# Layer-norm work of a token tower's front moved from GpSimd and ScalarE to VectorE, with a new order of stages

## Chip, cores, metric
One Trainium2 chip, one core. The metric is device microseconds (us) of one execution. PE is TensorE, DVE is VectorE, ACT is ScalarE, POOL is GpSimd, SP is SyncE.

## The reference, cut to what matters
16 sequences of 128 tokens, width 128. Each token is embedded, normalised, convolved with a gate, normalised, sent through a spiking attention, normalised again, and routed to 2 of 16 experts.

```
x  = emb[ids] + pos;  x = layer_norm(x, g1, b1)                     # norm 0
y  = conv(x, conv_w) + conv_b;  a, g = split(y);  glu = a * sigmoid(g)
h  = layer_norm(glu + x, g2, b2)                                    # norm 1
n  = layernorm(h)                                                   # norm 2
q, k, v = spikes(n @ Wq.T, n @ Wk.T, n @ Wv.T)                      # 0 or 1
h  = h + (causal(q k^T) > 0.1) @ v
n  = layernorm(h)                                                   # norm 3
out = h + n + sum over the 2 best of 16 experts of weight * (gelu(n @ W1 + b1) @ W2 + b2)
```

## The kernel before
**Tiling.** The sequences go in four groups (g = 0 to 3) of four (s = 0 to 3); a group's tile is 128 partitions (tokens) x 512. "stats1.2" below is stage stats1 of group 2.

**Front.** Each engine is one in-order queue, and engines meet by semaphores. The order inside a queue is written out by hand: `STAGES` gives each stage a start time per group, and `front()` runs an engine's stages sorted by these numbers. The numbers decide the order alone; nothing waits for a clock. A group goes: x0 (PE looks the embedding up into `bank[0]`), norm 0, xhatT (PE turns it), x1T (ACT evacuates it), conva and convg (PE, 12 matmul passes of 512 columns), a and tanh (ACT), glu (DVE), z (PE turns back into `bank[1]`), norm 1, h0, norm 2, xaT, qk and v (PE), spikes (DVE), score, mask, attn, h1out, norm 3, xfT, logits (PE), choose (DVE picks two experts), rank (PE), slot (DVE computes the rows), scatter.

**A norm.** `layer_stats` on DVE: four `bn_stats` (L580), four `bn_aggr` (L583). `rsqrt` on POOL: four small instructions (L247 to L250), among them the power -0.5 (L249). `normalise` on ACT: four activations of 128x128 (L461). For norm 1, POOL then multiplies by g2 (`scale_g2`, L405) and DVE adds b2 (`make_h0`, L609).

**Scatter.** POOL writes the normalised rows of each sequence to the experts' slots in DRAM: `scatter_rows`, two indirect DMAs per sequence, 32 in all (L415). They wait for `slots_ready` (DVE, L678) and share POOL's queue with `rsqrt` and `scale_g2`. SP loads the experts' first tile only when all 32 have landed (`sp.wait_ge(rows_out, 16 * TOPK * SEQS)`, L322).

**Experts and end.** 48 tiles: PE L963, L976, L986; ACT L523, L533; DVE L751 (copies W1) and L756; POOL L430 (48 scatters of results). Then the results are read back and summed (L544, L765, L773, L441).

**Banks.** x0 of a group waits for x1T of the group before (`bank[0]`); logits waits for slot of the group before (`bank[7]`).

Of the kernel before, what the change touches and what calls it, by code (L numbers as in the profile page):

```python
# [34 lines left out]
def tower_kernel(nc, x, emb, pos, g1, b1, conv_w, conv_b, g2, b2, Wq, Wk, Wv, Wr, br, W1, fb1, W2, fb2, out):  # L35
# [26 lines left out]
    with ExitStack() as ctx:  # L62
# [153 lines left out]
        STAGES = dict(weights=(9.0, 9.1, 9.2, 9.3), x0=(6.0, 17.4, 32.6, 48.8), stats0=(8.3, 19.7, 34.9, 52.1), rsqrt0=(9.8, 21.2, 36.4, 53.6),  # L216
                      ln0=(11.2, 23.2, 38.2, 55.3), xhatT=(13.0, 25.4, 40.9, 57.1), x1T=(13.7, 26.2, 41.7, 58.1),
                      conva=(14.7, 27.1, 45.7, 59.8), a=(17.5, 30.1, 48.6, 62.7), convg=(19.6, 29.8, 42.9, 62.5),
                      tanh=(22.5, 32.7, 45.8, 65.4), glu=(23.3, 33.6, 49.6, 66.5), z=(24.7, 38.3, 54.5, 71.5),
                      stats1=(25.5, 39.1, 56.0, 73.0), rsqrt1=(27.0, 40.6, 57.5, 75.4), ln1=(28.3, 42.5, 58.9, 76.8),  # L220
                      scale=(30.3, 44.4, 60.9, 79.2), h0=(31.4, 45.6, 62.6, 81.5), stats2=(32.2, 46.4, 63.4, 82.3),
                      rsqrt2=(33.6, 47.8, 64.8, 83.9), ln2=(35.0, 49.3, 66.2, 85.7), xaT=(36.8, 51.1, 68.0, 87.5),
                      xaTout=(37.6, 51.8, 68.8, 88.6), qk=(39.0, 52.6, 69.5, 89.3),
                      spikes_qk=(41.1, 54.7, 71.6, 92.1), v=(41.5, 57.7, 74.9, 91.3), score=(42.6, 56.2, 73.1, 93.6),
                      spikes_v=(42.7, 58.8, 77.8, 93.4), mask=(43.4, 57.3, 74.3, 94.1),
# [789 lines left out]
```

## Time and profile before

| | us |
|---|---|
| median of 3 runs (lowest, highest) | 220.07 (217.99, 221.53) |
| the profiled execution | 218.44 |
| its span, first to last instruction | 216.7 |
| front, to the end of the last scatter L415 | 128.4 |
| experts and end | the rest |

The page gives each engine's busy time and the chain of work that ended last; the timeline gives the start, the duration and what an instruction waited for. Busy time is an average over stages with different limits, so the front is read by its timeline.

### The profile page before, as it was taken

The page shows a single profiled execution, that of the slowest core. Times are in us where ns is not written, and L with a number is a line of the kernel's source. Part 1 is how long each engine was busy: PE and PEld are TensorE (multiplying, and loading weights), DVE is VectorE, ACT ScalarE, POOL GpSimd, SP SyncE. Part 2 cuts the span into 40 slices and gives each one's busy share as a digit, 9 for nine tenths or more (in the row PEclk, how much of TensorE's full clock was granted, in tenths as well). Part 3 has the DMA queues.
Part 4 walks back from the last instruction along what each step waited for, and adds up shares of the span by engine and source line. Part 5 has one row for each costly group of instructions (what it writes and reads, how often), then busy time and mean ns, then how long its engine had stood idle before and what let it go on. Part 6 is the DMA issues. An engine that isn't in the chain of part 4 may idle for free.

```text
span 216.7 us, 3389 instructions
## 1 busy us (share of the span) xinstructions
PE 144.9 (67%) x769; PEld 99.8 (46%) x769; DVE 94.1 (43%) x376; ACT 86.1 (40%) x252; POOL 120.6 (56%) x183
## 2 busy tenths in 40 slices
PE   3939589899878870099061673999999999940000
PEld 1624244464453360064040322987877899940000
DVE  2400425446947586208408932334554323220174
ACT  2041343544483622170050031666555687820330
POOL 6210344443653477877776750377777777777160
PEclk9999969679999797557955596799999999996555
DMA  1799200000000010001111542233434332000576
GB/s 41 207 385 393 109 0 3 3 0 2 0 0 0 0 51 28 25 25 50 50 37 38 174 130 50 74 109 108 124 113 112 109 100 66 18 18 12 170 218 194
DMA packets 23179, 18.11 MB, mean 84 GB/s; under 512 B 3249, under 2 KB 20971, under 8 KB 23032
## 3 DMA queue, kind: packets, MB, share of 16 engines
q1 hardware_dynamic: 19448, 13.08, 20.7%
q0 software_dynamic: 2560, 4.27, 5.8%
q10 hardware_dynamic: 1152, 0.54, 0.9%
q8 instruction: 7, 0.11, 0.2%
q14 instruction: 12, 0.10, 0.2%
HBM read 11.42 MB, written 7.51 MB: 87 GB/s over the span
## 4 chain that ended last, share of the span: by engine, by line
PE 47%; POOL 20%; DVE 10%; issue 9%; DMA 6%; ACT 5%; SPq 1%; DVEq 0%; POOLq 0%; ACTq 0%
PE bank L986 12%; PE bank L976 10%; PE bank L848 8%; POOL slots L415 7%; POOL rs_work L249 5%; POOL parts L430 3%; PE bank L963 3%; DMA work_b<-parts 2%; PE bank L915 2%; PE bank L817 2%; DVE stats L580 2%; ACT work_b L461 2%; DVE work_c L773 2%; PE bank L878 2%; PE bank L879 2%
## 5 line engine op out<-in xcount | busy, mean ns | idle before, releaser
L430 POOL DMA_INDIRECT parts<-work_a,xt x48 | 47.2, 983 | 24.5 <-DVE work_a L756 14.1
L415 POOL DMA_INDIRECT slots<-stage,slot_of x32 | 32.6, 1020 | 11.9 <-issue 10.0
L533 ACT ACTIVATE act_hT<-bank,tile_b 128x128 f32<-128x128 f32 x96 | 30.1, 364 | 19.3 <-PE bank L976 19.3
L986 PE MATMUL bank<-w_sb,act_hT 128*128 (+1 forms) x192 | 32.3, 292 | 1.2 <-ACT act_hT L533 0.2
L756 DVE TENSOR_TENSOR work_a<-bank,fb_bc 128x128 f32<-128x128 f32 x48 | 14.0, 292 | 34.6 <-PE bank L986 33.7
L986 PEld LDWEIGHTS bank<-w_sb,act_hT 128*128 128x128 f32 x192 | 25.6, 193 | 7.1 <-issue 6.7
L848 PE MATMUL bank<-x1T,convw_sb 128*128 128x512 f32 x48 | 25.3, 681 | 1.8 <-ACT x1T L472 1.8
L247 POOL TENSOR_SCALAR rs_work<-mean_var 128x4 f32<-128x4 f32 x16 | 3.8, 234 | 36.8 <-DVE mean_var L583 36.3
L976 PE MATMUL bank<-xtT,tile_w 128*128 128x128 f32 x128 | 20.9, 288 | 0.3 <-issue 0.3
L976 PEld LDWEIGHTS bank<-xtT,tile_w 128*128 128x128 f32 x128 | 18.1, 205 | 0.5 <-issue 0.5
L249 POOL TENSOR_TENSOR rs_work<-rs_work,minus_half 128x4 f32<-128x4 f32 x16 | 16.6, 1038 | 1.3
L963 PE MATMUL bank<-ident,xt 128*128 128x128 f32 x48 | 13.8, 287 | 4.7 <-DMA xt<-slots 4.7
L848 PEld LDWEIGHTS bank<-x1T,convw_sb 128*128 128x128 f32 x48 | 10.0, 217 | 13.9 <-issue 12.7
L461 ACT ACTIVATE stage<-h,rs_work 128x128 f32<-128x128 f32 x16 | 6.6, 482 | 23.8 <-POOL rs_work L250 23.8
L817 PE MATMUL bank<-ident,stage 128*128 128x128 f32 x16 | 5.4, 405 | 15.5 <-ACT stage L461 15.3
L461 ACT ACTIVATE work_b<-bank,rs_work 128x128 f32<-128x128 f32 x32 | 12.1, 462 | 8.3 <-POOL rs_work L250 8.3
L523 ACT ACTIVATE xtT<-bank 128x128 f32<-128x128 f32 x48 | 13.3, 278 | 4.8 <-PE bank L963 4.8
L580 DVE BATCH_NORM_STATS2 stats<-bank 128x6 f32<-128x128 f32 x32 | 7.1, 284 | 16.9 <-PE bank L828 13.8
L751 DVE COPY tile_w<-w_sb 128x256 f32 x32 | 11.8, 367 | 5.0 <-PE bank L976 2.7
L817 PEld LDWEIGHTS bank<-ident,stage 128*128 128x128 f32 x16 | 2.8, 178 | 17.8 <-ACT stage L461 17.8
L976 PE MATMUL bank<-xtT,w_sb 128*128 128x128 f32 x64 | 9.8, 275 | 0.0
L963 PEld LDWEIGHTS bank<-ident,xt 128*128 128x128 f32 x48 | 7.2, 149 | 5.5 <-DMA xt<-slots 5.5
(142 smaller groups left out, 229.9 us busy)
## 6 DMA issues: line engine op xcount, KB each, us to landing
xt<-slots SPq DMA_DIRECT2D x48, 66.0 KB, 1.9
w_sb<-in_L_ffn_W_dram SPq DMA_DIRECT2D x1, 2048.0 KB, 8.8
fb_bc<-in_L_ffn_b_dram SPq DMA_DIRECT2D x1, 1024.0 KB, 5.3
work_b<-parts SPq DMA_DIRECT2D x4, 256.0 KB, 3.8
work_a<-parts SPq DMA_DIRECT2D x4, 256.0 KB, 5.2
out_dram<-work_c SPq DMA_DIRECT2D x4, 256.0 KB, 2.2
parts<-work_a,xt POOLq DMA_INDIRECT x48, 2.3
slots<-zero_rows SPq DMA_DIRECT2D x9, 66.0 KB, 5.1
```

Source lines behind the costliest of these rows:

```text
L249: link(pool.tensor_tensor(rstd, v, minus_half[:], ALU.pow))
L415: pool.indirect_dma_start(out=slots, out_offset=bass.IndirectOffsetOnAxis(ap=slot_of[:, g, k, s:s + 1].bitcast(U32), axis=0), in_=stage[:, ...
L430: pool.indirect_dma_start(out=parts, out_offset=bass.IndirectOffsetOnAxis(ap=xt[:, u, ROW_PLACE:ROW_PLACE + 1].bitcast(U32), axis=0), in_= ...
L461: act.activation(dst[s], src[s], ACT.Identity, scale=rs_work[:, 8, at, s:s + 1], bias=rs_work[:, 9, at, s:s + 1]).then_inc(normed[which], 1)
L523: act.activation(xtT[:, j % HB, :], bank[j % XB][:, 0:P], ACT.Copy).then_inc(t_xT, 1)
L533: last = act.activation(act_hT[:, b, c, :], bank[2 + b][:, c * P:(c + 1) * P], ACT.Gelu, bias=tile_b1[:, c, j:j + 1])
L756: dve.tensor_tensor(y_sb[:, u, :], bank[5 + b][:, 0:D], flat(fb2_bc[:, expert_of(j), :]), ALU.add).then_inc(t_y, 1)
L817: last = pe.transpose(blocks(dst, s), src[s], ident[:])
L848: last = pe.matmul(by_seq(acc[:]), convw_sb[:, w, half * D:(half + 1) * D], x1T[:, g, :, w:w + L], start=(w == 0), stop=(w == TAPS - 1))
L963: pe.transpose(bank[j % XB][:, 0:P], xt[:, u, 0:D], ident[:]).then_inc(t_xT_psum, 1)
L976: last = pe.matmul(bank[2 + b][:, c * P:(c + 1) * P], w1[:, c * P:(c + 1) * P], xtT[:, b, :], start=True, stop=True)
L986: last = pe.matmul(bank[5 + j % 2][:, 0:D], act_hT[:, b, c, :], flat(w2_sb[:, expert_of(j), c, :]), start=(c == 0), stop=(c == 1))
```

## The change
1. Statistics: `bn_stats` keeps the figures of even and odd elements apart, so one instruction reads two sequences interleaved (256 elements) and gives both. Two of them replace four `bn_stats` and four `bn_aggr`; one small `tensor_scalar` makes variance + eps.
2. POOL keeps only the power; `scale_g2` and three of `rsqrt`'s four instructions go.
3. Norms 1, 2 and 3 are applied on DVE: norm 1 by (z - mean) * g2 (`centre_z`, beside the power) and then * rstd + b2 (`make_h0`); norms 2 and 3 by one `tensor_scalar` per sequence. Norm 0 stays on ACT, with its shift made on DVE.
4. `STAGES` has new numbers, so every queue has a new order. On PE, x0.1 stands ahead of conva.0, x0.2 ahead of z.0, x0.3 ahead of v.0, and xhatT.3, convg.3, conva.3 ahead of xfT.0; on POOL the scatters are mixed with the powers in another order.

The queues after the change, from the new numbers:

```
PE   x0.0 weights xhatT.0 x0.1 conva.0 convg.0 xhatT.1 x0.2 z.0 conva.1 convg.1 xhatT.2 xaT.0 x0.3 v.0 z.1 qk.0
     conva.2 convg.2 score.0 xaT.1 xhatT.3 attn.0 z.2 convg.3 conva.3 xfT.0 qk.1 logits.0 xaT.2 v.1 z.3 rank.0 ...
DVE  ... mask.0 glu.2 h1out.0 stats3.0 stats1.2 centre.2 ln3.0 h0.2 stats2.2 glu.3 ln2.2 spikes_qk.1 choose.0
     spikes_v.1 slot.0 mask.1 stats1.3 h1out.1 stats3.1 centre.3 spikes_qk.2 ln3.1 mask.2 h0.3 stats2.3 choose.1
     spikes_v.2 slot.1 ln2.3 h1out.2 stats3.2 ln3.2 spikes_qk.3 mask.3 choose.2 spikes_v.3 slot.2 h1out.3 ...
POOL ... pow3.0 pow1.2 pow2.2 scatter3.0 scatter2.0 pow3.1 pow1.3 scatter0.0 scatter1.0 pow2.3 scatter0.1 pow3.2
     scatter2.1 scatter3.1 scatter1.1 scatter1.2 pow3.3 scatter2.2 scatter0.2 scatter3.2 and the four of group 3
```

```diff
-        def rsqrt(pool, link, mark, at):
-            var, mean = mean_var[:, at, :, 1], mean_var[:, at, :, 0]
-            v, minus, rstd, shift = (rs_work[:, i, at, :] for i in (0, 1, 8, 9))
-            mark(pool.tensor_scalar(minus, mean, -1.0, None, ALU.mult))
-            link(pool.tensor_scalar(v, var, LN_EPS, None, ALU.add))
-            link(pool.tensor_tensor(rstd, v, minus_half[:], ALU.pow))
-            return pool.tensor_tensor(shift, minus, rstd, ALU.mult)
...
+                    pool.wait_ge(stats_ready[which], g + 1)
+                    pool.tensor_tensor(rstd[:, at, :], var_eps[:, at, :], minus_half[:], ALU.pow).then_inc(ln_ready[which], 1)
...
             def layer_stats(g, which, src):
-                made = [mark(dve.bn_stats(stats[:, which, g, s, :], blocks(src, s))) for s in range(GS)]
-                for s in range(GS):
-                    dve.wait_ge(dve_chain, made[s])
-                    last = dve.bn_aggr(mean_var[:, which * GROUPS + g, s, :], stats[:, which, g, s, :])
-                last.then_inc(stats_ready[which], 1)
+                for s in range(0, GS, 2):
+                    last = dve.bn_stats(stats[:, at, s:s + 2, :].rearrange("p s v -> p (s v)"),
+                                        src[:, s * D:(s + 2) * D].rearrange("p (s d) -> p d s", d=D))
+                link(last)
+                dve.tensor_scalar(var_eps[:, at, :], stats[:, at, :, 2], 1.0 / D, LN_EPS, ALU.mult,
+                                  ALU.add).then_inc(stats_ready[which], 1)
...
+            def normalise(g, which, src, dst):
+                dve.wait_ge(ln_ready[which], g + 1)
+                for s in range(GS):
+                    dve.tensor_scalar(dst[s], src[s], mean_of(which, g, s), rstd_of(which, g, s), ALU.subtract,
+                                      ALU.mult).then_inc(normed[which], 1)
...
+            def shift_x0(g):
+                dve.wait_ge(ln_ready[0], g + 1)
+                dve.scalar_tensor_tensor(out=shift0[:, g, :], in0=stats[:, g, :, 1], scalar=-1.0, in1=rstd[:, g, :],
+                                         op0=ALU.mult, op1=ALU.mult).then_inc(shift_ready, 1)
...
+            def centre_z(g):
+                made = [mark(dve.scalar_tensor_tensor(
+                    out=blocks(work["centred"][:, g, :], s), in0=blocks(bank[1], s), scalar=mean_of(1, g, s), in1=g2_bc[:],
+                    op0=ALU.subtract, op1=ALU.mult)) for s in range(GS)]
...
             def make_h0(g):
-                dve.wait_ge(scaled_ready, g + 1)
-                dve.tensor_tensor(by_seq(h0[:, g, :]), by_seq(work["scaled"][:, g, :]),
-                                  b2_bc[:].unsqueeze(1).broadcast_to([P, GS, D]), ALU.add).then_inc(h0_ready, 1)
+                dve.wait_ge(ln_ready[1], g + 1)
+                for s in range(GS):
+                    dve.wait_ge(dve_chain, centred_at[g][s])
+                    last = dve.scalar_tensor_tensor(
+                        out=blocks(h0[:, g, :], s), in0=blocks(work["centred"][:, g, :], s), scalar=rstd_of(1, g, s),
+                        in1=b2_bc[:], op0=ALU.mult, op1=ALU.add)
+                last.then_inc(h0_ready, 1)
```

## Rows read from the trace of the kernel before
**Rows 1.** The page: busy time by engine, and the chain that ended last.
```profile
PE 144.9 (67%) x769; PEld 99.8 (46%) x769; DVE 94.1 (43%) x376; ACT 86.1 (40%) x252; POOL 120.6 (56%) x183
...
PE 47%; POOL 20%; DVE 10%; issue 9%; DMA 6%; ACT 5%; SPq 1%; DVEq 0%; POOLq 0%; ACTq 0%
```
**Rows 2.** Timeline, end of the front: start us, us, engine, line [idle before <-releaser].
```profile
116.83 0.17 DVE L678 CAST slot_of<-slot_f 128x8 int32<-128x8 f32 x1
...
117.78 0.96 POOL L415 DMA_INDIRECT slots<-stage,slot_of  x1 [0.93 <-DVE slot_of L678]
...
127.44 0.96 POOL L415 DMA_INDIRECT slots<-stage,slot_of  x1 [0.30 <-issue]
```
**Rows 3.** Timeline, from slot.2 to slot.3.
```profile
103.72 0.17 DVE L678 CAST slot_of<-slot_f 128x8 int32<-128x8 f32 x1
...
105.93 0.96 POOL L415 DMA_INDIRECT slots<-stage,slot_of  x1 [0.30 <-issue]
106.97 0.23 POOL L247 TENSOR_SCALAR rs_work<-mean_var 128x4 f32<-128x4 f32 x1
...
108.94 1.65 ACT L461 ACTIVATE stage<-h,rs_work 128x128 f32<-128x128 f32 x4 [12.46 <-POOL rs_work L250]
109.43 1.10 POOL L415 DMA_INDIRECT slots<-stage,slot_of  x1 [0.52 <-issue]
...
113.73 0.23 DVE L650 TENSOR_TENSOR logits<-bank,br_bc 128x64 f32<-128x64 f32 x1 [8.06 <-PE bank L915]
...
115.89 0.21 DVE L668 TENSOR_TENSOR chosen_sum<-group_sum,chosen_sum 128x16 bf16<-128x16 f32 x1
```
**Rows 4.** Timeline, PE between conv.3 and rank.0, and slot.0.
```profile
63.55 5.40 PE L848 MATMUL bank<-x1T,convw_sb 128*128 128x512 f32 x12
...
69.10 0.20 PE L923 MATMUL bank<-region_b,ones_row_b 1*128 1x64 bf16 x1
...
72.81 0.17 DVE L678 CAST slot_of<-slot_f 128x8 int32<-128x8 f32 x1
```
**Rows 5.** Groups by line, shapes kept apart: busy us, mean ns | idle before.
```profile
L249 POOL TENSOR_TENSOR rs_work<-rs_work,minus_half 128x4 f32<-128x4 f32 x16 | 16.6, 1038 | 1.3
...
L751 DVE COPY tile_w<-w_sb 128x256 f32 x32 | 11.8, 367 | 5.0 <-PE bank L976 2.7 <-issue 2.3
...
L580 DVE BATCH_NORM_STATS2 stats<-h 128x6 f32<-128x128 f32 x32 | 7.0, 280 | 0.2
...
L773 DVE SCALAR_TENSOR_TENSOR work_c<-work_a,w_top,work_d 128x128 f32<-128x128 f32 x16 | 4.9, 380 | 0.0
...
L667 DVE TENSOR_REDUCE group_sum<-chosen_b 128x16 f32<-128x64 bf16 x4 | 1.0, 261 | 0.1
...
L730 DVE TENSOR_REDUCE w_work<-exps 128x16 f32<-128x256 f32 x1 | 0.4, 420 | 2.8 <-ACT top_exps L518 2.8
```
**Rows 6.** Timeline, PE: conv at the lower and the higher clock, and a lookup.
```profile
15.21 4.61 PE L848 MATMUL bank<-x1T,convw_sb 128*128 128x512 f32 x6 [0.96 <-ACT x1T L472]
...
20.61 1.15 PE L828 MATMUL bank<-emb_sb,onehot 16*128 16x128 f32 x8
...
46.84 5.37 PE L848 MATMUL bank<-x1T,convw_sb 128*128 128x512 f32 x12
```
**Rows 7.** Timeline: a scatter beside a DVE sum; a W1 copy inside a scatter.
```profile
86.44 0.69 DVE L609 TENSOR_TENSOR h<-work_c,b_bc 128x512 f32<-128x512 f32 x1 [1.98 <-POOL work_c L405]
86.58 1.44 POOL L415 DMA_INDIRECT slots<-stage,slot_of  x1 [0.17 <-issue]
...
141.17 0.98 POOL L430 DMA_INDIRECT parts<-work_a,xt  x1 [0.31 <-issue]
...
141.69 0.28 DVE L751 COPY tile_w<-w_sb 128x256 f32 x1
```
**Rows 8.** Windows: us; busy us of PE, PEld, DVE, ACT, POOL; granted clock; DMA share; GB/s.
```profile
21.00:37.00 16.00, 12.90 (x38) 6.01 (x38) 5.96 (x28) 5.74 (x12) 6.51 (x14) 0.89 0.14 55
37.00:54.00 17.00, 15.87 (x60) 9.07 (x59) 9.25 (x34) 8.36 (x20) 6.87 (x15) 0.80 0.01 1
```

More of the change, by code:

```diff
@@ L210, in by_seq @@
             return ap.rearrange("p (s n) -> p s n", n=n)
[L216 to L225, printed above, removed]
-                      attn=(48.4, 65.3, 78.6, 95.0), h1out=(48.9, 65.8, 79.4, 95.6), stats3=(50.9, 67.7, 80.2, 96.4),
-                      rsqrt3=(52.3, 69.1, 82.7, 98.3), ln3=(53.6, 70.5, 84.1, 99.7), xfT=(55.4, 72.3, 85.9, 101.5),
-                      xfTout=(56.9, 73.0, 87.4, 102.2), copy=(57.5, 72.3, 88.0, 101.5),
-                      logits=(58.7, 73.8, 88.1, 103.0), choose=(59.9, 75.0, 89.4, 104.2),
-                      rank=(65.6, 77.9, 92.3, 107.1), slot=(69.0, 78.7, 94.9, 107.8),
-                      scatter2=(70.3, 85.1, 104.6, 108.7), scatter1=(72.9, 87.7, 95.8, 113.8),
-                      scatter0=(76.6, 90.2, 99.5, 116.4), scatter3=(92.8, 80.2, 102.1, 111.3))
@@ L420, in _ @@
             scatter_of = {f"scatter{s}": partial(scatter_rows, s) for s in range(GS)}
-            front(rsqrt0=scale_and_shift(0), rsqrt1=scale_and_shift(1), rsqrt2=scale_and_shift(2),
-                  rsqrt3=scale_and_shift(3), scale=scale_g2, **scatter_of)
+            front(pow0=power(0), pow1=power(1), pow2=power(2), pow3=power(3), **scatter_of)
             last_place = pool.to_reg(TOPK * T - 1)
@@ L505, in evacuate_xfT @@
                 act.activation(work["xfT"][:, g, :], bank[6][:], ACT.Copy).then_inc(xfT_ready, 1)
-            front(weights=weights, ln0=norm_x0, x1T=evacuate_x1T, tanh=gate_tanh, a=gate_a, ln1=norm_z,
-                  ln2=norm_h0, xaTout=evacuate_xaT, ln3=norm_h1, copy=copy_rows,
-                  xfTout=evacuate_xfT)
+            front(weights=weights, ln0=norm_x0, x1T=evacuate_x1T, tanh=gate_tanh, a=gate_a, xaTout=evacuate_xaT,
+                  copy=copy_rows, xfTout=evacuate_xfT)
             act.wait_ge(count_ready, 1)
@@ L614, in stats_h0, with norm_h0, norm_h1 @@
                 layer_stats(g, 2, h0[:, g, :])
+            def norm_h0(g):
+                normalise(g, 2, parts_of(h0, g), parts_of(work["xa"], g))
+            def norm_h1(g):
+                normalise(g, 3, parts_of(h1, g), [stage[:, 0, g, s, 0:D] for s in range(GS)])
             def spikes_qk(g):
@@ L679, in slots_of @@
                                 slot_f[:, g, :]).then_inc(slots_ready, 1)
-            front(stats0=stats_x0, glu=glu, stats1=stats_z, h0=make_h0, stats2=stats_h0, spikes_qk=spikes_qk,
-                  spikes_v=spikes_v, mask=route_mask, h1out=make_h1, stats3=stats_h1, choose=choose, slot=slots_of)
+            front(stats0=stats_x0, shift0=shift_x0, glu=glu, stats1=stats_z, centre=centre_z, h0=make_h0, stats2=stats_h0,
+                  ln2=norm_h0, spikes_qk=spikes_qk, spikes_v=spikes_v, mask=route_mask, h1out=make_h1, stats3=stats_h1,
+                  ln3=norm_h1, choose=choose, slot=slots_of)
             dve.wait_ge(count_psum, 1)
@@ L723, in _ @@
             dve.wait_ge(h1_ready, GROUPS)
+            dve.wait_ge(normed[3], GS * GROUPS)
             for g in range(GROUPS):
```

84 lines of the change are left out of this document (44 added, 40 removed).

## Prediction
> **What bounds the kernel now.** The page comes first. PE is busy for two thirds of the span, and nearly half of the chain that ended last is PE's [rows 1]. But the expert tiles are untouched by this change and hold a good part of that, so neither share prices the change. What it touches ends with the last scatter, so the timeline there comes second: slot.3 (group 3's slots) is ready at 117.0, POOL starts group 3's eight scatters 0.78 later and ends them at 128.4, 10.6 us after the first began [rows 2]. SP's first tile load waits for all 32. So the change is worth what it moves the end of this queue, and everything behind it shifts along.
>
> Third, the step from slot.2 (103.9) to slot.3 (117.0), 13.1 us, shows what the late front consists of [rows 3]. Two scatters stand ahead of rsqrt3.3 on POOL, so its first instruction starts only at 106.97; four POOL instructions take until 108.9; ACT normalises in 1.65; turn, evacuation and logits take from 110.6 to 113.7; choose takes 2.4 and slot 0.9. The reader should see a latency chain that crosses POOL twice, no full engine. Fourth, the start of the scatters: rank.0 stands behind 5.4 us of conv.3 on PE, so slot.0 comes only at 73.0 [rows 4].
>
> **The prices.** One 256-element reduce takes 0.42, a 128-element `bn_stats` 0.28, a tiny DVE operation 0.2 or a little less [rows 3, 5]. Two interleaved `bn_stats` and the small one come to 0.35 + 0.42 + 0.2, so 1.0 per norm, against 1.2 now. An interleaved read by `bn_stats` does not stand in the trace. Below: nothing extra, as the contiguous reduce. Above: the 64-element strided reduce took 0.261; if all of that went by elements, 256 would take 1.04. I take the lower end, because 0.261 lies near the fixed cost that two points show (256 elements 0.42, a tiny one 0.2), and keep the other for the range. A power takes 1.04 [rows 5], 1.1 with its semaphores; three POOL instructions that went with it fall, 0.85 of the 1.97 between 106.97 and 108.94 [rows 3].
>
> `centre_z` and `make_h0` are four scalar_tensor_tensor each: 16 of that form took 4.9 us, so 1.2 for four [rows 5]. Centring runs beside the power. Norm 2 or 3 is four `tensor_scalar` of 128 elements, a form the trace lacks at this size. At most they cost as the above, 1.2; at least 0.8, since a 256-element copy takes 0.28 where the reduce takes 0.42 [rows 5, 7]. I take 1.0, between, against 1.65 on ACT. The 0.2 of shift0 adds to DVE and stands in norm 0's path; it takes back a quarter of what norm 0's shorter POOL step gives. Every 512-column DVE operation is 0.7 [rows 7].
>
> **The new order up to slot.0.** x1T.0 comes as now, near 15.0 (shift0.0 stands behind the three `find_rows` on DVE, so norm 0 of group 0 gains 0.2 at most). A conv pair costs 5.4 on PE at the higher granted clock and a half pair 4.6 at the lower [rows 6]; x0 is two such passes (0.9) and a lookup (1.15), so 2.0, or 4.0 at the lower clock; four turns half a lookup, 0.6; v 1.1; qk four passes, 1.8. PE: 15.0 + x0.1 4.0 + conv.0 5.4 + turn 0.6 = 25.0; x1T.1 behind tanh.0 on ACT, 0.9 of waiting: 25.9; x0.2 2.0 + z.0 0.6 = 28.5. From here DVE leads: stats0.2 first, stats1.0 by 29.9, power 1.2 beside centre.0, h0.0 by 32.2, shift and stats2.0 by 33.4, power by 34.6, norm 2 by 35.7. PE meanwhile does conv.1, then from 35.9 x0.3 2.0, v.0 1.1, z.1 0.6, qk.0 1.8, conv.2 5.4, to 46.8. On DVE stats1.1, centre.1 and both spikes_qk.0 end at 43.1; h0.1, shift, stats2.1, power and norm 2 add 4.6: 47.7. Here mask.0 starts.
>
> Now DVE is never idle until slot.0: mask.0, glu.2, h1out.0, glu.3, spikes_qk.1, spikes_v.1 are nine 0.7 (6.3); three stats 3.0; centre.2 and h0.2 2.4; ln3.0 and ln2.2 2.0; choose.0 2.4 and slot.0 0.9. Sum 17.0: slot.0 at 64.7, 8.3 earlier than now. PE's conv.3 is done by 57, out of rank.0's way.
>
> **From slot.0 to the end.** A hop between slots is scatter lag 0.78, power 1.1, ln3 1.0, then 3.1 to choose, 2.4 and 0.9 [rows 3], which is 9.3, plus the scatters ahead of the power at 1.26 each (0.96 busy and 0.30 between). Hop 0 to 1 has four (5.0) and spikes_v.2 (0.7): 15.0. Hop 1 to 2 has two and spikes_v.3: 12.5. Hop 2 to 3: 11.8, where 13.1 stands now. slot.3 comes at 104.0 and the last eight scatters could start at 104.8. POOL's own queue must allow it: 64.7 + 0.8 + 24 scatters 30.2 + five powers 5.5 + four changes from powers to scatters (0.52 idle and 0.14 in the longer first one, 0.66 [rows 3]) 2.6 + about 0.5 for slot.2 = 104.3. Two limits half a microsecond apart, so a gain on one alone is soon stopped by the other. With 10.6 for the eight: 115.4, against 128.4, 13.0 earlier.
>
> Two things take back. *Clock:* in 21 to 54 the granted clock averaged 0.89 and 0.80 [rows 8]; between the levels 2.4 and 1.2 GHz that is 3.5 + 6.8 = 10.3 us at the lower. My sum prices all of PE after 19 at the higher. New gaps (near 25, 35, 47) are about 1 us each; I take one spell of 4 us at the lower level, 2.0. *Port:* a DVE sum with two SBUF inputs ran into a scatter and it took 1.44 in place of 0.96 [rows 7], 0.5 a time; h0.3 meets scatters once: 0.5. The W1 copies lie among scatters and average 0.367 where an undisturbed one takes 0.28 [rows 5, 7], 0.09 each; the 16 `tensor_scalar` of ln3.1, ln2.3, ln3.2 and ln3.3 so cost about 1.0 more. Together 3.5. The gain is 9.5.
>
> A copy that began in the middle of a scatter (141.69, inside 141.17 to 142.15) still took 0.28 [rows 7]. By the Trainium skill, "SBUF — State Buffer", section "Who interferes with whom", a VectorE instruction in a two-port mode, which fp32 `tensor_scalar` between SBUF tensors can enter, and a GpSimd instruction take the shared ports exclusively, and the loser waits for the whole instruction. By the row the port costs 1.0 here, by that rule 7.9 (the third rival). The trace agrees in part: some copies are stretched, that one is not.
>
> The change puts POOL waits into DVE's queue. The dearest is ln3.1: pow3.1 stands behind four scatters, and behind ln3.1 queue mask.2 and h0.3, for which PE's attn.2 and xaT.3 wait; the 15.0 of hop 0 to 1 holds this wait, and h0.3 still comes near 75, where it is 86.4 now [rows 7], so group 3 does not set the hops.
>
> ACT's freed time (three norms) is worth nothing by itself, as ACT waits for others in the front; ACT's remaining evacuations come ready sooner. No DMA changes. SP's loads and the zero fills hang on slot.3 and the last scatter and move along.
>
> **Sum.** The profiled execution took 218.44, 1.6 below the median 220.07. 218.44 - 9.5 = 208.9; against the median, 220.07 - 9.5 = **210.6**, which I give. This case's own range is 206 to 214.
>
> **Rivals.**
> 1. *More gain.* The clock stays up and the port costs nothing: 220.07 - 13.0 = 207, a little less with 0.8 for a norm. For: gaps are short. Against: [rows 8]. 0.10.
> 2. *DVE becomes dearer.* The interleaved read costs twice per element. From 128 to 256 elements the rows differ by 0.14; doubling gives 0.28 per instruction, 0.56 per norm; nine norms stand on the path (three up to mask.0, three in the DVE stretch, three in the hops): 5.0. 210.6 + 5.0 = 215.6. For: DVE is full before slot.0. Against: the strided reduce is cheap. 0.18.
> 3. *The ports lock.* Of each of the four norms beside scatters two operations find a scatter running (the first two fit in the 0.52 before it) and wait 0.98 each: 7.9 in place of the 1.0 counted: 217.5, hardly faster. For: 1.44 at 86.58. Against: 0.28 at 141.69. 0.13.
> 4. *Slower: the clock.* PE's new order is thinner between 21 and 54, with ACT and POOL steps replaced by DVE's, and PE is granted the lower level throughout. 33 us at half rate do 16.5 us of work less: 210.6 + 16.5 - 2.0 = 225. It decides from 9.5 us lost, so 19 us at the lower level beyond my 4, more than twice the 10.3 of now. Against: the gaps are about as long as now's. 0.07.
>
> My forecast has 0.52. That the change doesn't do what it says is covered: if POOL's floor were the old one, its 32 scatters would still start 8 us sooner.
>
> **Chances.** A measurement of this kernel can tell about 2% from no change, so faster means below 215.7. Forecast, rival 1 and half of rival 2: 0.71. Within 2%: the other half and rival 3, 0.22. Slower: rival 4, 0.07. The range is 205.5 to 218: below, rival 1 with the cheapest norms (1.5 more); above, it takes in rivals 2 and 3.
>
> **What would show it.** slot.0 near 65 and its first scatter within 1 us; DVE without idle time from mask.0 to slot.0; stats at 1.0; slots 15, 12.5 and 12 apart; POOL without a hole over 1 us from 65 on; the last scatter's end near 119. It is wrong if `bn_stats` takes over 0.6, if `tensor_scalar` beside scatters takes about 1, if the granted clock between 21 and 54 lies near 0.5, or if slot.0 comes after 70: then the DVE order, not POOL, sets the front.

## The result, and the profile after

The changed kernel takes 206.53 us (median of 10 runs, 205.31 to 208.53); the kernel before took 220.00 beside it (10 runs, 217.99 to 222.81). The medians differ by 13.5 us. The ratio is 0.9412, 95% interval 0.9377 to 0.9446, which is 12.9 us of 220. Ratios here leave out slow executions, those more than 1.5% above the fastest of the same kernel, of which the kernel before has more. Forecast were 9.5 less, 210.6, with a range of 205.5 to 218.

| us | before | after |
|---|---|---|
| median of the runs | 220.00 | 206.53 |
| profiled execution, and its span | 218.44, 216.7 | 207.72, 206.0 |
| mask.0 starts | 47.43 | 50.55 |
| slot.0 / slot.1 / slot.2 / slot.3 ready | 72.98 / 82.68 / 103.89 / 117.00 | 66.46 / 81.43 / 93.74 / 105.52 |
| end of the last scatter | 128.40 | 116.37 |

The two profiled executions differ by 10.7, not 13.5: that of before lies 1.6 below its median, that of after 1.2 above. What follows accounts for these two executions.

The page after, busy time and chain [rows 1 before]:

```profile
PE 145.4 (71%) x769; PEld 100.2 (49%) x769; DVE 103.4 (50%) x360; ACT 66.9 (32%) x204; POOL 102.7 (50%) x127
...
PE 50%; DVE 17%; POOL 10%; issue 8%; DMA 7%; ACT 5%; SPq 1%; POOLq 1%; DVEq 0%; ACTq 0%
```

POOL lost 18 us of work and ACT 19, DVE gained 9, and POOL's share of the chain halved. The busy shares alone would not have said by how much the end moves: that is on the timeline after [rows 2, 3, 4, 6, 7 before], in order of time:

```profile
18.82 7.87 PE L849 MATMUL bank<-x1T,convw_sb 128*128 128x512 f32 x12
...
30.90 6.87 PE L849 MATMUL bank<-x1T,convw_sb 128*128 128x512 f32 x12
...
44.51 5.31 PE L849 MATMUL bank<-x1T,convw_sb 128*128 128x512 f32 x12
...
50.55 0.69 DVE L627 SCALAR_TENSOR_TENSOR routed<-bank,causal 128x512 bf16<-128x512 f32 x1
...
64.69 0.20 PE L924 MATMUL bank<-region_b,ones_row_b 1*128 1x64 bf16 x1 [1.20 <-DVE chosen_b L661]
...
66.29 0.17 DVE L677 CAST slot_of<-slot_f 128x8 int32<-128x8 f32 x1
...
81.26 0.17 DVE L677 CAST slot_of<-slot_f 128x8 int32<-128x8 f32 x1
...
84.64 1.04 POOL L380 TENSOR_TENSOR rstd<-var_eps,minus_half 128x4 f32<-128x4 f32 x1
...
93.57 0.17 DVE L677 CAST slot_of<-slot_f 128x8 int32<-128x8 f32 x1
...
94.52 0.95 POOL L387 DMA_INDIRECT slots<-stage,slot_of  x1 [1.25 <-DVE slot_of L677]
...
97.83 1.28 DVE L553 TENSOR_SCALAR stage<-h,stats,rstd 128x128 f32<-128x128 f32 x4 [2.38 <-POOL rstd L380]
97.99 1.09 POOL L387 DMA_INDIRECT slots<-stage,slot_of  x1 [0.20 <-issue]
...
100.32 1.89 PE L916 MATMUL bank<-wr_sb,work_d 128*128 128x16 f32 x8 [0.69 <-ACT work_d L461]
...
105.35 0.17 DVE L677 CAST slot_of<-slot_f 128x8 int32<-128x8 f32 x1
...
106.30 0.96 POOL L387 DMA_INDIRECT slots<-stage,slot_of  x1 [0.91 <-DVE slot_of L677]
...
115.42 0.95 POOL L387 DMA_INDIRECT slots<-stage,slot_of  x1 [0.30 <-issue]
...
121.04 0.33 PE L964 MATMUL bank<-ident,xt 128*128 128x128 f32 x1 [2.57 <-DMA xt<-slots]
```

To be seen, from top to bottom: conv.0 and conv.1 partly at half rate (7.87 and 6.87, where conv.2 takes 5.31); mask.0 at 50.55; rank.0 no longer behind a conv on PE, it waits 1.20 for DVE's chosen_b instead [rows 4 before]; one power and one norm where before stood four POOL instructions and ACT's 1.65 [rows 3 before]; eight scatters from 106.30 to 116.37, still waiting 0.91 for slot.3. The front ends 12.0 earlier. Behind it this execution takes 1.3 longer than that of before (91.4 against 90.0). The two repeats below take 89.4 and 90.4 there, so the 1.3 is a difference between executions and not a cost of the change.

The 12.0 do not grow evenly. mask.0 comes 3.1 later than before, slot.0 6.5 earlier, slot.1 only 1.2 earlier, slot.2 10.1, slot.3 11.5. The largest step, 8.9, lies between slot.1 and slot.2 (21.2 before, 12.3 after). The kernel before, there:

```profile
82.51 0.17 DVE L678 CAST slot_of<-slot_f 128x8 int32<-128x8 f32 x1
...
84.10 0.36 DVE L583 BATCH_NORM_AGGREGATE mean_var<-stats 128x2 f32<-128x6 f32 x4
...
89.35 0.24 POOL L247 TENSOR_SCALAR rs_work<-mean_var 128x4 f32<-128x4 f32 x1
...
97.46 0.23 DVE L650 TENSOR_TENSOR logits<-bank,br_bc 128x64 f32<-128x64 f32 x1 [9.14 <-PE bank L915]
```

The statistics of norm 3 of group 2 were ready at 84.46, but POOL came to its rsqrt only at 89.35, 4.9 later: a scatter, `scale_g2` and two more scatters stood ahead in its queue. After the change they are ready at 84.05 and the power starts at 84.64. This wait gives 4.3 of the 8.9. The shorter power and norm give 1.3, the way from the norm to choose 1.4, and from choose to the slots, where rank.2 stood behind qk.3 and v.3 on PE, 2.8; the statistics themselves come 0.8 later after slot.1. So POOL's queue is read directly here, as the place where operations and order meet.

The prices, as groups by line (busy us, mean ns | idle before) [rows 5 before]:

```profile
L387 POOL DMA_INDIRECT slots<-stage,slot_of x32 | 31.8, 995 | 19.1 <-DVE slot_of L677 10.9 <-issue 8.2
L380 POOL TENSOR_TENSOR rstd<-var_eps,minus_half 128x4 f32<-128x4 f32 x16 | 16.3, 1026 | 44.8 <-DVE var_eps L541 44.7
L538 DVE BATCH_NORM_STATS2 stats<-h 128x6 f32<-128x256 f32 x16 | 6.1, 423 | 0.2
L538 DVE BATCH_NORM_STATS2 stats<-bank 128x6 f32<-128x256 f32 x16 | 6.1, 421 | 14.1 <-PE bank L829 14.1
L553 DVE TENSOR_SCALAR stage<-h,stats,rstd 128x128 f32<-128x128 f32 x16 | 4.8, 364 | 4.8 <-POOL rstd L380 4.8
...
L591 DVE SCALAR_TENSOR_TENSOR work_b<-bank,stats,g_bc 128x128 f32<-128x128 f32 x16 | 4.5, 344 | 0.0
L553 DVE TENSOR_SCALAR work_a<-h,stats,rstd 128x128 f32<-128x128 f32 x16 | 4.5, 343 | 2.2 <-POOL rstd L380 2.2
```

The interleaved read takes 0.42 for 256 elements, from PSUM as from SBUF, what the contiguous reduce of that size took [rows 5 before]; a contiguous `bn_stats` of 256 stands in no trace here. The norms on DVE take 0.343, beside scatters 0.364.

And the windows (columns as in [rows 8]):

```profile
21.00:37.00 16.00, 14.99 (x39) 7.07 (x39) 6.86 (x23) 5.31 (x12) 3.04 (x4) 0.89 0.15 60
37.00:54.00 17.00, 15.58 (x71) 8.88 (x70) 13.18 (x37) 6.19 (x12) 3.02 (x3) 1.00 0.00 1
...
92.00:106.00 14.00, 5.13 (x29) 3.62 (x29) 7.70 (x35) 1.13 (x2) 9.80 (x11) 0.50 0.14 45
...
31.00:33.00 2.00, 2.00 (x4) 0.92 (x4) 1.93 (x9) 0.00 (x0) 0.71 (x1) 0.50 0.00 0
```

The last line shows where the spell at the lower of the clock's two levels (1.2 GHz, where 2.4 is the higher) lies: inside conv.1, which starts at 30.90, about 3 us after PE waited 1.01 for x1T.1. From 37 to 54 the clock stays at the higher level now (1.00, 0.80 before); from 92 to 106, with PE busy for 5.13 of 14 us, it is at the lower one throughout.

### The profile page after: what moved, and what is told of

The parts are those of the page before. It is cut to its first block, busy times and chain, and to the rows that moved or that the text cites. A ratio compares the mean times of both kernels' runs of the same rounds, so it can differ in the third digit from the quotient of the medians.

```text
span 206.0 us, 3276 instructions
## 1 busy us (share of the span) xinstructions
PE 145.4 (71%) x769; PEld 100.2 (49%) x769; DVE 103.4 (50%) x360; ACT 66.9 (32%) x204; POOL 102.7 (50%) x127
## 4 chain that ended last, share of the span: by engine, by line
PE 50%; DVE 17%; POOL 10%; issue 8%; DMA 7%; ACT 5%; SPq 1%; POOLq 1%; DVEq 0%; ACTq 0%
PE bank L987 13%; PE bank L977 11%; PE bank L849 10%; POOL slots L387 4%; POOL parts L401 3%; PE bank L788 3%; PE bank L829 3%; PE bank L964 3%; PE bank L916 2%; DMA work_b<-parts 2%; DMA slots<-stage,slot_of 2%; DVE work_c L774 2%; PE bank L818 2%; POOL rstd L380 2%; DVE spike_v L623 1%
## 5 line engine op out<-in xcount | busy, mean ns | idle before, releaser
L401 POOL DMA_INDIRECT parts<-work_a,xt x48 | 47.1, 981 | 25.9 <-DVE work_a L757 17.9
L387 POOL DMA_INDIRECT slots<-stage,slot_of x32 | 31.8, 995 | 19.1 <-DVE slot_of L677 10.9
L380 POOL TENSOR_TENSOR rstd<-var_eps,minus_half 128x4 f32<-128x4 f32 x16 | 16.3, 1026 | 44.8 <-DVE var_eps L541 44.7
L977 PEld LDWEIGHTS bank<-xtT,tile_w 128*128 128x128 f32 x128 | 17.9, 202 | 0.6 <-ACT xtT L478 0.6
L849 PEld LDWEIGHTS bank<-x1T,convw_sb 128*128 128x128 f32 x48 | 10.5, 225 | 12.8 <-issue 12.8
L964 PE MATMUL bank<-ident,xt 128*128 128x128 f32 x48 | 13.5, 282 | 3.4 <-DMA xt<-slots 3.4
L752 DVE COPY tile_w<-w_sb 128x256 f32 x32 | 10.7, 334 | 5.1 <-PE bank L977 2.8
L538 DVE BATCH_NORM_STATS2 stats<-bank 128x6 f32<-128x256 f32 x16 | 6.1, 421 | 14.1 <-PE bank L829 14.1
L457 ACT ACTIVATE stage<-stage 128x512 f32<-128x512 f32 x4 | 2.5, 631 | 26.1 <-DVE stage L553 26.1
L766 DVE SCALAR_TENSOR_TENSOR work_d<-work_b,w_top,h 128x128 f32<-128x128 f32 x4 | 1.7, 413 | 13.5 <-DMA work_b<-parts 13.5
L977 PEld LDWEIGHTS bank<-xtT,w_sb 128*128 128x128 f32 x64 | 8.4, 192 | 0.0
L432 ACT ACTIVATE work_b<-bank,shift,rstd 128x128 f32<-128x128 f32 x16 | 6.0, 458 | 6.8 <-DVE shift L563 6.8
L448 ACT ACTIVATE work_d<-bank,cols 128x512 f32<-128x512 f32 x4 | 2.7, 687 | 16.8 <-PE bank L849 16.8
```

What stands on the lines that cost most here:

```text
L380: pool.tensor_tensor(rstd[:, at, :], var_eps[:, at, :], minus_half[:], ALU.pow).then_inc(ln_ready[which], 1)
L387: pool.indirect_dma_start(out=slots, out_offset=bass.IndirectOffsetOnAxis(ap=slot_of[:, g, k, s:s + 1].bitcast(U32), axis=0), in_=stage[:, ...
L401: pool.indirect_dma_start(out=parts, out_offset=bass.IndirectOffsetOnAxis(ap=xt[:, u, ROW_PLACE:ROW_PLACE + 1].bitcast(U32), axis=0), in_= ...
L752: dve.tensor_copy(tile_w1[:, j % WB, :], flat(w1_sb[:, expert_of(j), :])).then_inc(t_w1, 1)
L849: last = pe.matmul(by_seq(acc[:]), convw_sb[:, w, half * D:(half + 1) * D], x1T[:, g, :, w:w + L], start=(w == 0), stop=(w == TAPS - 1))
L964: pe.transpose(bank[j % XB][:, 0:P], xt[:, u, 0:D], ident[:]).then_inc(t_xT_psum, 1)
```

## Experiments

Slots are given as the ends of their casts, "end" as the end of the last scatter, each from one profiled execution; ratios are to the kernel before, run beside it.

**The same kernel again.** Two repeats, to see how far one execution speaks for the kernel.

> The changed kernel as it is, so that the three runs beside it have it on the same chip. All theories: a ratio of 0.94 to the kernel before.

> The changed kernel once more, on the same chip as the fillers, to compare with: 205.5 to 207 us, slots at 66.5, 81.5, 93.8 and 105.6.

Measured 206.05 (ratio 0.9401, 0.9346 to 0.9456) and 205.48 (0.9406, 0.9375 to 0.9437). The profiled execution of the first repeat follows the one shown above within 0.6 us (slots 66.50, 81.46, 93.78, 105.56, end 116.95). That of the second does not; its timeline, and its window:

```profile
18.82 6.82 PE L849 MATMUL bank<-x1T,convw_sb 128*128 128x512 f32 x12
...
29.71 5.32 PE L849 MATMUL bank<-x1T,convw_sb 128*128 128x512 f32 x12
...
48.10 0.69 DVE L627 SCALAR_TENSOR_TENSOR routed<-bank,causal 128x512 bf16<-128x512 f32 x1
...
63.85 0.17 DVE L677 CAST slot_of<-slot_f 128x8 int32<-128x8 f32 x1
...
112.99 0.96 POOL L387 DMA_INDIRECT slots<-stage,slot_of  x1 [0.30 <-issue]
```
```profile
21.00:37.00 16.00, 14.64 (x49) 7.07 (x49) 7.91 (x26) 7.17 (x14) 3.04 (x4) 1.00 0.17 65
```

One kernel, two executions. conv.1 has no spell at the lower level here (granted clock 1.00 where 0.89 stood) and takes 1.55 less; the wait of 1.01 ahead of it is the same, so that gap alone does not decide. conv.0 takes 1.05 less: its first matmuls still go at half the rate of its last, for about 2 us less long, in a stretch whose granted clock reads 1.00 in both. mask.0 and slot.0 come 2.4 earlier, and everything behind keeps it (end 113.95). The 1.5 in conv.1 is the clock term of the forecast, isolated: the granted clock shows it. The 1.0 in conv.0 is not, as the granted clock shows nothing there, and what halves its first matmuls stays open; the same holds for the 4.61 of [rows 6], over which the granted clock reads 1.00 too (14.8 to 21), though the prediction took it for the lower clock. The pair also warns how to read the single profiles below: 2.4 us of a slot can differ by chance. The trials of old statistics, of norms on ACT and the combined order had 1.00 there too, the others 0.79 to 0.89.

**Each half alone.** The new operations under the stage numbers of before, and the old operations under the new numbers (a stage that has no number in the other list takes that of its nearest relative):

```diff
-        STAGES = dict(... pow1=(28.4, 41.2, 54.3, 73.4), centre=(28.5, 41.1, 54.0, 70.5) ...
+        STAGES = dict(... pow1=(27.0, 40.6, 57.5, 75.4), centre=(27.0, 40.6, 57.5, 75.4) ...
```
```diff
-        STAGES = dict(... rsqrt1=(27.0, 40.6, 57.5, 75.4), ln1=(28.3, 42.5, 58.9, 76.8) ...
+        STAGES = dict(... rsqrt1=(28.4, 41.2, 54.3, 73.4), ln1=(28.9, 42.8, 55.1, 74.0) ...
```

> The changed operations in the queue order of the kernel before (shift0 just ahead of ln0, centre right behind stats1). Theory A, both parts are needed: rank.0 again stands behind conv.3 on PE, so slot.0 comes at 68 to 71 (72.98 before, 66.46 after), but a norm is 1.5 to 2.5 us shorter, so the hops between slots shrink by about 1.5 us each; 212 to 216 us. Rival B, the order alone makes the gain: within 2% of 220. Rival C, the operations alone make it: 206 to 208.

> The operations of the kernel before in the changed queue order (ln1 and scale just ahead of h0). Theory A: POOL carries four instructions per norm and scale_g2 again, and the order was made for shorter ones; slot.0 near 70, hops 1.5 us longer each than after, 213 to 218 us. Rival B, the order alone makes the gain: 206 to 208. Rival C, the operations alone make it: 220 or above.

New operations, old order: 216.85 (4 runs, 213.65 to 218.46), ratio 0.9813, 0.9593 to 1.0034; slot.0 at 80.06, end 128.12. The profiled execution is the longest of the four, so its times stand up to 4.8 us too late. Old operations, new order: 230.61, ratio 1.0539, 1.0466 to 1.0612, slot.0 at 82.61, end 139.5. Neither half carries the gain. By the ratio the first half gains 4 of the 12.9 us, which is the time expected of it, though the interval takes in no gain at all; its slot.0 comes far later than the 68 to 71 expected. The second half was expected to gain and lost 5%. The timeline of the first shows why slot.0 is late:

```profile
67.57 7.60 PE L877 MATMUL bank<-x1T,convw_sb 128*128 128x512 f32 x12
75.00 0.39 PE L930 MATMUL bank<-spike_v,routed 128*128 128x128 bf16 x4
75.32 0.20 PE L952 MATMUL bank<-region_b,ones_row_b 1*128 1x64 bf16 x1
```

mask.0 came at 49.95, as early as in the changed kernel, but conv.3 still stands ahead of rank.0 in PE's queue, so rank.0 waits for its end. That conv ran partly at the lower clock (7.60 where 5.40 stood, granted clock 0.74 from 66 to 80), so about 2 of the delay belong to this execution. What the cheap norms give, the order of before hands back here. The other way round, the new numbers send DVE into waits for POOL's and ACT's long steps: 4.45, 3.11 and 5.35 us ahead of three h0, each for `scale_g2`, and mask.0 comes only at 58.39.

**The parts of the operations.** Four `bn_stats` and four `bn_aggr` back in place of the interleaved pair:

```diff
-                for s in range(0, GS, 2):
-                    last = dve.bn_stats(stats[:, at, s:s + 2, :].rearrange("p s v -> p (s v)"),
-                                        src[:, s * D:(s + 2) * D].rearrange("p (s d) -> p d s", d=D))
+                made = [mark(dve.bn_stats(stats[:, at, s, :], blocks(src, s))) for s in range(GS)]
+                for s in range(GS):
+                    dve.wait_ge(dve_chain, made[s])
+                    last = dve.bn_aggr(mean_var[:, at, s, :], stats[:, at, s, :])
```

> The changed kernel with the old statistics: four bn_stats and four bn_aggr per norm and the small instruction behind them, all else as after. A norm's statistics then take about 1.4 us instead of 0.97, 0.43 more. Theory A: nine norms stand on the path (three up to mask.0, three in the full DVE stretch, three in the hops): 3.9 us, 210.4. Rival: from slot.0 on POOL's queue alone sets the end, so only the six ahead of it count, 2.6, 209.1. Rival: the statistics are hidden, 206.5 to 207.5.

Measured 209.71 (0.958, 0.9514 to 0.9646), 3.2 above the changed kernel's median and 3.7 by the ratios (0.0168 of 220), end 118.86. The time is too coarse to choose between the 3.9 of the first theory and the 2.6 of its rival, but the slots (69.05, 83.79, 95.67, 107.47) choose: the hops are 14.7, 11.9 and 11.8, no longer than in the changed kernel. The statistics in the hops cost nothing, as the power behind them waits for scatters in POOL's queue anyway; the delay lies ahead of slot.0, which is 2.6 later than in the execution shown above. So it is the rival's path, six norms and not nine. How large it is stays open: beside the second repeat, whose granted clock from 21 to 37 this execution shares, slot.0 is 5.0 later.

POOL's three small instructions back around each power, their results unused:

```diff
+                    link(pool.tensor_scalar(extra[:, 0, at, :], var_eps[:, at, :], -1.0, None, ALU.mult))
+                    link(pool.tensor_scalar(extra[:, 1, at, :], var_eps[:, at, :], LN_EPS, None, ALU.add))
-                    pool.tensor_tensor(rstd[:, at, :], ...).then_inc(ln_ready[which], 1)
+                    link(pool.tensor_tensor(rstd[:, at, :], var_eps[:, at, :], minus_half[:], ALU.pow))
+                    pool.tensor_tensor(extra[:, 2, at, :], extra[:, 0, at, :], rstd[:, at, :],
+                                       ALU.mult).then_inc(ln_ready[which], 1)
```

> The changed kernel with POOL's three small instructions put back around each power (their results are not used), 0.85 to 0.95 us more per norm. Theory A: POOL's queue from slot.0 on holds five powers, 4.5 us more, and up to mask.0 three to four norms wait for a power, 2 to 3 us more; 212.5 to 214. Rival, VectorE sets the front and POOL has room: 207 to 208.5.

Measured 219.79 (4 runs, 215.98 to 221.7, too scattered for a ratio); slots 73.45, 89.38, 103.43, 116.01, end 127.40, 11.0 later, in an execution of 219.26, 3.3 above the shortest (215.98). One norm of it on POOL:

```profile
37.86 0.23 POOL L381 TENSOR_SCALAR extra<-var_eps 128x4 f32<-128x4 f32 x1 [1.16 <-DVE var_eps L546]
38.17 0.23 POOL L382 TENSOR_SCALAR extra<-var_eps 128x4 f32<-128x4 f32 x1
38.48 1.04 POOL L383 TENSOR_TENSOR rstd<-var_eps,minus_half 128x4 f32<-128x4 f32 x1
39.60 0.20 POOL L384 TENSOR_TENSOR extra<-extra,rstd 128x4 f32<-128x4 f32 x1
```

Each power's step grows from 1.04 to 1.94 (37.86 to 39.80), 0.9 a norm. The expectation, 212.5 to 214, counted too few of them. In this execution mask.0 is 4.2 later (54.78), the stretch from mask.0 to slot.0 2.8 longer, and the three hops 1.0, 1.7 and 0.8: 10.5 together. Not all of it is POOL's: the granted clock from 37 to 54 is 0.90 here, 1.00 in the changed kernel, worth up to 1.7. The shortest execution lies 9.5 above the changed kernel's median and 2 to 3 below the three shortest of the kernel before in the same job (218.2 to 219.2). With one such execution the size is rough, but it is the dearest single part.

Norms 2 and 3 back on ACT, with the shift made by DVE as for norm 0:

```diff
+            def act_h1(g):
+                norm_on_act(g, 3, [blocks(h1[:, g, :], s) for s in range(GS)],
+                            [stage[:, 0, g, s, 0:D] for s in range(GS)])
-            def norm_h1(g):
-                normalise(g, 3, parts_of(h1, g), [stage[:, 0, g, s, 0:D] for s in range(GS)])
```

> The changed kernel with norms 2 and 3 applied by ScalarE again (VectorE makes the shift, 0.16, ScalarE four activations, 1.65, against 1.12 on VectorE). Theory A: a norm on the path gets 0.8 longer, two up to mask.0 and three in the hops, 4.0, and the full VectorE stretch ahead of slot.0 loses two norms, about 1.9, so 2 us slower than the changed kernel. Rival, VectorE is what bounds the front: 1 us or more faster, as it loses 0.95 for each of eight norms. Rival, the waits move to ScalarE's queue and block its evacuations: 4 us slower or more.

```profile
63.65 0.69 DVE L597 SCALAR_TENSOR_TENSOR work_a<-work_c,work_d 128x512 f32<-128x512 f32 x1 [2.75 <-ACT work_d L467]
```

Measured 211.62 (0.9609, 0.9543 to 0.9675), 5.6 above the repeat in the same job (206.05), 4.6 by the ratios. The first theory's 2 missed; this is the size of the last rival (4 or more), and its pattern shows. DVE lost two norms between mask.0 and slot.0, yet the stretch is 1.9 longer, as DVE now waits 0.91 and 2.75 for ACT's gates: tanh.2 stands behind a norm in ACT's queue and starts 1.2 after conv.2's end, at 52.95 (in the changed kernel at its end, 49.86), and conv.3 and the last gate come later in turn. Part of the 2.75 is a conv.3 of 6.63, partly at the lower clock. Every hop is longer as well (15.7, 12.9, 12.4), by 0.6 to 0.8, as ACT's norm takes 1.65 [rows 3] where DVE's takes 1.11, and needs the shift first.

The three parts come to 17 to 19 us, more than the whole gain: each was put back into an order made for all three, so they cannot be added up.

**What limits the late front.** Ten bf16 matmuls (result unused) while PE waits ahead of the last turn:

```diff
             def turn_xf(g):
+                if g == GROUPS - 1:
+                    for _ in range(10):
+                        pe.matmul(bank[2][:], ident_b[:], ones_b[:].unsqueeze(1).broadcast_to([P, 4, P]), start=True,
+                                  stop=True)
```

> The changed kernel with ten matmuls into an unused bank ahead of xfT.3, where TensorE waits 4.5 us for norm 3. If they lift the granted clock, the turn takes 0.7 in place of 1.4 and logits.3 0.95 in place of 1.9, so slot.3 comes about 1.3 earlier than 105.5. Theory A, two limits lie half a microsecond apart: POOL still has group 2's scatters to finish (its last ends at 105.4), so group 3's first starts 0.5 to 0.7 earlier and the time falls by no more. Rival, the slots alone set the end: 1.3 less. Rival, POOL alone: no change.

```profile
99.87 1.07 PE L920 MATMUL bank<-wr_sb,work_d 128*128 128x16 f32 x8 [0.82 <-ACT work_d L461]
```
```profile
104.00 0.96 POOL L387 DMA_INDIRECT slots<-stage,slot_of  x1 [0.30 <-issue]
105.26 0.96 POOL L387 DMA_INDIRECT slots<-stage,slot_of  x1 [0.30 <-issue]
```

logits.3 takes 1.07 in place of 1.89 (PE's and POOL's timelines), the window 92 to 106 has a granted clock of 0.62 in place of 0.50, and the hop to slot.3 falls from 11.78 to 10.96. Group 3's first scatter (105.26) now follows group 2's last without a wait: of the wait of 0.91 only the 0.30 that lies between any two scatters is left, and POOL's own queue is the limit: in the changed kernel it lay 0.6 ahead of the chain's; the forecast had half a microsecond. Time 204.74 (0.9353, 0.929 to 0.9417), 1.3 below the repeat in the same job, with overlapping intervals: the time would fit the rival's 1.3 as well, so it is the row that decides for the first theory.

A third order, which brings choose.0 forward (xfT.0, logits.0 and rank.0 ahead of conva.3, ln3.0 ahead of centre.2):

```diff
-  xfT=(58.2, ...), logits=(61.1, ...), choose=(62.8, ...), rank=(65.3, ...), ln3=(55.2, 73.5, ...)
+  xfT=(52.5, ...), logits=(52.7, ...), choose=(56.5, ...), rank=(53.3, ...), ln3=(53.5, 60.0, ...)
```

> The changed operations in a third order, from what the traces show: norm 3 of group 0 ahead of centre.2 and choose.0 ahead of glu.3, ln2.2 and spikes_qk.1 on VectorE; xfT.0, logits.0, qk.1, rank.0 and v.1 ahead of conva.3 on TensorE; one pair of scatters between pow3.1 and pow1.3 on POOL. Theory A: slot.0 comes at 62 to 64 in place of 66.5 and POOL's queue starts that much earlier; the later hops give part back, as group 3 gets later by what group 0 gains; 1 to 3 us less than the changed kernel. Rival, the late hops are set by group 3's chain alone: no change, or slower by up to 2 us.

```profile
68.22 1.43 POOL L408 TENSOR_TENSOR rstd<-var_eps,minus_half 128x4 f32<-128x4 f32 x1
...
80.87 1.14 POOL L415 DMA_INDIRECT slots<-stage,slot_of  x1 [3.21 <-DVE slot_of L705]
```

slot.0 is 4.2 earlier (62.22), slot.1 1.4, slot.3 1.2: the hop from slot.0 to slot.1 grew from 15.0 to 17.9, and POOL stood idle 3.21 before group 1's scatters, as choose.1 queued behind group 3's h0 and statistics on DVE (its logits were ready at 73.3, it began at 76.44). Time 205.38 (0.9388, 0.9334 to 0.9441): as the changed kernel. The step of slot.0 came as expected, the 1 to 3 us of time did not.

The same with choose.1 and slot.1 ahead of h0.3 and stats2.3, and the ten fillers:

> The third order again, with choose.1, spikes_v.2 and slot.1 now ahead of h0.3 and stats2.3 on DVE (so that group 1's choice no longer waits behind group 3's h0), and the ten filler matmuls ahead of the last turn. Theory (latency chain up to slot.1, then POOL's own queue is the limit): slot.1 at 78 (80.1 in the third order, 81.5 in the changed kernel), and from there POOL has 24 scatters of 1.26 and four powers and changes of about 1.7 each ahead of it: 78 + 0.9 + 30.2 + 4 x 0.9 = 112.7 for the last scatter's end, 4.2 earlier than in the changed kernel's second run (116.95); time about 202. Rival (the queue behind is a latency chain all along: h0.3 later means ln2.3 and the hops later): slot.2 and slot.3 stay where the third order has them (92.5, 104.4) less the filler's 0.8, the end is at 115 and the time 204 to 205.

```profile
78.18 1.04 POOL L408 TENSOR_TENSOR rstd<-var_eps,minus_half 128x4 f32<-128x4 f32 x1 [3.69 <-DVE var_eps L569]
```

The hole was moved, not closed: pow2.3 stands ahead of group 1's scatters in POOL's queue and now waits 3.69 for stats2.3. slot.1 came at 76.04, 2 earlier than expected, but the end only at 114.2, in an execution of 204.91, the shortest of seven. The median is 207.26 (0.9472, 0.9419 to 0.9525): no better than the changed kernel, and the 202 of the theory missed.

Twenty-two fillers, wherever PE waits from attn.1 on:

> The changed kernel with 22 filler matmuls (128x512, bf16, result unused) where TensorE waits in the late front: five ahead of attn.1, three ahead of qk.2, two before and two behind the turn of xfT.1, ten ahead of xfT.3. In the changed kernel logits.1 takes 1.89 and v.2 2.06, xaT.2's successors likewise, twice what logits.2 (1.06) and v.3 (1.14) take. Theory A (the low clock lengthens the chain up to slot.1, and POOL has 3.7 us of holes ahead of the slots that can be closed): logits.1 near 1.0, slot.1 about 1.0 to 1.5 earlier than 81.5, slot.3 1.8 to 2.3 earlier than 105.6, the last scatter's end near 115, time 1.5 to 2.5 below the changed kernel's in this job. Theory B (fillers stand in TensorE's queue ahead of what is waited for, so they give back what they gain): slot.1 within 0.5 of 81.5, time as with the ten alone, 0 to 1.3 below.

```profile
68.32 1.10 PE L885 MATMUL bank<-work_b,wqkvT 128*128 128x512 f32 x2 [0.43 <-DVE h L633]
...
75.47 1.89 PE L927 MATMUL bank<-wr_sb,work_d 128*128 128x16 f32 x8
```

They helped qk.2 (1.10, where the second repeat has 2.04), not logits.1 (1.89), and the hop from slot.0 to slot.1 stayed 15.0: it does not hang on qk.2. Whether a faster logits.1 would shorten it was not reached. Time 204.78 (0.9356, 0.9318 to 0.9394), beside 205.48 for the repeat in the same job. Both filler kernels lie about 1 us below the changed kernel, with overlapping intervals: whether that is real stays open.

**The form of the norm.** Norms 2 and 3 with constants in the instruction; their statistics are left out of the computation, so this time is not the kernel's:

```diff
-                    dve.tensor_scalar(dst[s], src[s], mean_of(which, g, s), rstd_of(which, g, s), ALU.subtract,
+                    dve.tensor_scalar(dst[s], src[s], 0.0, 1.0, ALU.subtract,
```

> Norms 2 and 3 of DVE subtract 0.0 and multiply by 1.0, constants in the instruction, in place of the two per-partition operands (mean and rstd): their statistics are left out of the computation, all waits and stages stay. Theory A (what held the ports free is that an instruction with two per-partition operands goes at one element per cycle): the four then take the rate of a plain copy, about 0.28 to 0.33 for two halves' worth, four in 0.8 or less in place of 1.11, and next to scatters some get stretched to about 1. Theory B (the form is slow by itself): still 0.34 each and 1.11 for four, nothing moves. The time is not what it is for; 205 to 207 by either.

```profile
83.62 0.69 DVE L553 TENSOR_SCALAR stage<-h 128x128 f32<-128x128 f32 x4 [1.98 <-POOL rstd L380]
83.79 1.03 POOL L387 DMA_INDIRECT slots<-stage,slot_of  x1 [0.20 <-issue]
```

With constants one takes 0.220 in place of 0.343, four 0.63 to 0.69 in place of 1.11 to 1.28: the per-partition operands are what keeps the form slow. And even fast, the four end at 84.31, inside a scatter that runs from 83.79 to 84.82, with the longest at 0.281: nothing waits for the scatter's end. Time 204.43 (one run, from which nothing follows).

## Why the prediction was right, and where it was off

The side, the range and the main mechanism held: cheaper norms off POOL and an order made for them move the last scatter forward. The gain was larger than the 9.5 forecast, 13.5 by the medians. That the profiled pair shows 10.7, close to 9.5, is luck: the repeats' profiled executions, 206.34 and 204.34, lie 12.1 and 14.1 below that of before. The median, 206.53, is where the first rival has it (207, chance 0.10): of its two conditions, that the port takes nothing held, and that the clock stays up held in part.

- **The prices held.** Statistics 1.0: measured two `bn_stats` in 0.76 and the small one 0.17. Power 1.1: 1.03. centre and h0 1.2 each: 1.12 and 1.13. A norm 1.0: 1.11, within its bounds of 0.8 and 1.2. The second rival falls with the 0.42 of the interleaved read; the trial of the old statistics also shows that three of its nine norms, those in the hops, do not stand on the path.
- **Up to mask.0: 47.7 forecast**, with 2.0 for the clock taken back at the end of the sum. Measured 50.55, and 48.10 in the second repeat. The 2.0 came, but not as one spell in one of the "new gaps near 25, 35, 47". "My sum prices all of PE after 19 at the higher" is the step that missed: conv.0's first matmuls still ran at half rate, up to 2.5 over the 5.4 of the sum, at a granted clock that reads 1.00. The spell inside conv.1 (1.5) came in one execution and not in the other, and DVE's lead hides part of both. The fourth rival falls with the 1.00 from 37 to 54.
- **mask.0 to slot.0: 17.0 forecast, 15.9 measured**, in both executions, with DVE never idle, as said. The terms were priced from start to end, but the next instruction starts before the last has ended: nine 512-column operations lie 0.60 to 0.73 apart (5.8 in place of 6.3), centre.2 1.03 (1.2), two of the three statistics 0.88 (1.0), choose.0 and slot.0 2.24 and 0.80 (2.4 and 0.9).
- **Hops 15.0, 12.5, 11.8 forecast; 14.97, 12.31, 11.78 measured.** This is the best-read part: a chain from one slot to the next, each link a row of before. The forecast set its hops beside one hop of before, the last (13.1). The hop from slot.1 to slot.2, 21.2 before, it does not look at; the largest gain is there, and so the prediction adds up the new chain rightly without saying where the old one lost its time.
- **The port, 1.5, is the term that failed.** Of the four norms two took 1.28 (at 85.71 and 97.83), the others 1.12 and 1.11: 0.3 together; h0.3 (75.12) lengthened its scatters (74.62 and 75.96) to 1.03 and 1.13, 0.2 in place of 0.5. The scatters beside the norms (82.22, 85.88, 97.99) took 1.14, 1.09 and 1.09 in place of 0.96, another 0.4. So 1.0 of stretching is to be seen in the rows, but the hops hold it and came out at or below the forecast, with nothing left to take back. The W1 copies, from which the 1.0 was drawn, were the wrong neighbour: they have no per-partition operand. The third rival, 7.9 for ports that lock, falls too, and for the fast form as well, as the constants show. By the Trainium skill, "SBUF — State Buffer", section "Who interferes with whom", an instruction in a two-port mode and a GpSimd instruction shut each other out for a whole instruction: the norm at 83.62 to 84.31 does not wait for the scatter that begins inside it and lasts to 84.82, so for this indirect DMA the row decides against it. The same section of the Trainium skill has two SBUF inputs of VectorE contend with a GpSimd instruction that reads SBUF: that the trace bears out (in the third order a power beside glu at 68.22 took 1.43, where 1.04 is usual).
- **Two limits half a microsecond apart** is shown by the ten fillers. But "POOL without a hole over 1 us" was wrong: it waits 1.55 and 1.25 for slot.1 and slot.2. The working summed POOL's queue from slot.0 with small waits only; in truth POOL waited 3.7 us for the latency chain, with the 0.91 before slot.3. A change from power to scatter left it idle for 0.2 where the sum had 0.52. The two misses cancel, so that the half microsecond came out is partly luck.
- **Eight scatters 10.6: 10.07.** In this execution one of them is stretched (1.24, at 111.36) where before there were two (1.24 and 1.50). The repeats have 10.61 and 10.08, so this is chance.
- **Sum.** Forecast end of the front with all that was taken back 118.9, measured 116.4. Of the 2.5, port 1.5, mask.0 to slot.0 1.1, scatters 0.5, hops 0.2, less 0.85 for mask.0. "Everything behind it shifts along" held: the rest takes 90.0 us before and 91.4, 89.4 and 90.4 in three executions after.
- **That the change works as one** was not in the forecast's steps. It priced order and operations in one sum. Alone the operations gained 2%, with an interval that takes in no gain at all, and the order lost 5%; together they gain 6%. The step "PE's conv.3 is done by 57, out of rank.0's way" is one place where they meet: conv.3 starts at 53.11 in the changed kernel, at 65.17 with the old operations in the same order, where POOL and ACT hold the norms back. The wait for POOL between slot.1 and slot.2 is the other.
